# Convolution products of 256 columns computed in pieces of 64 columns

## What was changed

Each product whose width is 256 is issued as four matmuls of 64 columns, into four neighbouring column ranges of the same PSUM place. The weights of a tap are named anew in every call, so they are loaded for each piece. The 257-column products keep one matmul. The start flag is given to the first piece alone.

```diff
--- before.py
+++ after.py
@@ -1408,11 +1408,15 @@
                         taps = [OFF_TAPS + (9 * k + block) * BLOCK + i * D + m * P for i in range(4)]
                         if tap0:
                             taps = [OFF_E0 + k * D + m * P] + taps
+                        cuts = [(lo, V // 4) for lo in range(0, V, V // 4)] if width == V else [(0, width)]
                         for a, col in enumerate(taps):
                             for i, (w, v) in enumerate(((w_hi, seq_hi), (w_hi, seq_lo), (w_lo, seq_hi))):
-                                ins = nc.tensor.matmul(ps[:, bank, at:at + width], w[:, col:col + P], v[:, k, s, a:a + width],
-                                                       start=(k == 0 and a == 0 and i == 0),
-                                                       stop=(k == C - 1 and a == len(taps) - 1 and i == 2))
+                                for lo, n in cuts:
+                                    ins = nc.tensor.matmul(ps[:, bank, at + lo:at + lo + n], w[:, col:col + P],
+                                                           v[:, k, s, a + lo:a + lo + n],
+                                                           start=(k == 0 and a == 0 and i == 0 and lo == 0),
+                                                           stop=(k == C - 1 and a == len(taps) - 1 and i == 2),
+                                                           skip_group_check=len(cuts) > 1)
                             if k == C - 1 and a == len(taps) - 1:
                                 ins.then_inc(pe_c2, 1)
                             for f in between.pop((m, step), ()):
```

## What the kernel has to compute

```python
h = jnp.maximum(_layernorm(x, axis=-1), 0.0)
# layer 1, of h
xc = jnp.transpose(h, (0, 2, 1))
g = jax.nn.relu(_bn(_conv1d(xc, conv1_w, 0), ...))
g = _bn(_conv1d(g, conv2_w, 8), ...)                   # conv2_w: 256 x 256 x 17 taps
x_conv = jnp.transpose(jax.nn.relu(g + xc), (0, 2, 1))
...
gi = jnp.concatenate([x_conv, x_nmp], axis=-1) @ w_ih.T + b_ih
gh = h @ w_hh.T + b_hh
...
x = x + (1.0 - z) * nn_ + z * h
```

## Baseline

| | before |
|---|---|
| device time, median of 2 runs | 2396.22 us (2395.95 to 2396.5) |
| span of the profiled execution | 2395.5 us |
| PE busy | 2304.4 us, 96%, 15188 matmuls |
| PEld busy | 1505.2 us, 63%, 15188 loads |
| DVE, ACT, POOL busy | 1422.3, 874.8, 537.1 us |
| convolution products (L1413), busy | 699.2 + 698.3 + 698.1 us in 3 x 2560 matmuls |

### One profiled run, no edit

How to read it: one execution, slowest core, us unless ns; L and a number is a source line. 1 busy time by engine, 2 the same in 40 slices (tenths; PEclk the granted TensorE clock), 3 DMA queues, 4 the chain that set the end, 5 groups by cost and what they waited for, 6 DMA issues and landing times.

```text
span 2395.5 us, 41551 instructions
## 1 busy us (share of the span) xinstructions
PE 2304.4 (96%) x15188; PEld 1505.2 (63%) x15188; DVE 1422.3 (59%) x3077; ACT 874.8 (37%) x1538; POOL 537.1 (22%) x481
## 2 busy tenths in 40 slices
PE   6599999999999999999999999999999999999998
PEld 5475665747566485765747566574756647576673
DVE  6874664638467374745637465563846637474653
ACT  4342433324243332433334243332424333243431
POOL 1031221303122131311303122130312213131220
PEclk9799999999999999999999999999999999999998
DMA  5220211202121030211202021120211103021110
GB/s 194 88 61 27 67 58 45 71 11 88 36 63 62 11 98 18 85 40 46 71 18 93 23 73 53 44 72 18 85 33 63 62 11 98 18 85 40 38 51 27
DMA packets 68824, 134.53 MB, mean 56 GB/s; under 512 B 8438, under 2 KB 12150, under 8 KB 68598
## 3 DMA queue, kind: packets, MB, share of 16 engines
q1 hardware_dynamic: 65958, 128.96, 16.9%
q10 hardware_dynamic: 2640, 2.62, 0.3%
HBM read 114.32 MB, written 17.24 MB: 55 GB/s over the span
## 4 chain that ended last, share of the span: by engine, by line
issue 66%; POOL 18%; PE 11%; DVE 3%; ACT 1%; DMA 1%; POOLq 0%; SPq 0%; DVEq 0%; ACTq 0%
POOL a_lo L821 11%; PE ps L1413 4%; PE ps L1268 4%; POOL m_lo L817 3%; POOL a_hi L828 3%; PE ps L1361 2%; POOL rstd L811 1%; PE ps L508 0%; DVE w_lo L374 0%; PE ps L522 0%; PE ps L1346 0%; POOLq L820 0%; DMA w_raw<-in_weights 0%; DVE w_raw L388 0%; PE ps L557 0%
## 5 line engine op out<-in xcount | busy, mean ns | idle before, releaser
L1413 PE MATMUL ps<-seq_hi,w_hi 128*128 128x256 f16 (+1 forms) x2560 | 699.2, 273 | 0.2
L1413 PE MATMUL ps<-seq_hi,w_lo 128*128 128x256 f16 (+1 forms) x2560 | 698.3, 273 | 0.0
L1413 PE MATMUL ps<-seq_lo,w_hi 128*128 128x256 f16 (+1 forms) x2560 | 698.1, 273 | 0.0
L821 POOL TENSOR_TENSOR a_lo<-E,a_hi 128x512 f16<-128x512 f32 x256 | 310.4, 1215 | 697.6 <-ACT a_hi L886 697.4
L879 ACT ACTIVATE E<-ps,nsq 128x512 f32<-128x512 f32 x256 | 176.1, 688 | 484.3 <-PE ps L1346 348.6
L1094 DVE SCALAR_TENSOR_TENSOR E<-E,adj 128x512 f32<-128x512 f32 x256 | 203.6, 805 | 226.2 <-ACT E L879 226.0
L1413 PEld LDWEIGHTS ps<-seq_lo,w_hi 128*128 128x128 f16 x2560 | 250.2, 98 | 71.6
L828 POOL TENSOR_TENSOR a_hi<-h_hi,a_lo 128x512 f32<-128x512 f16 x64 | 85.7, 1339 | 930.9 <-ACT a_lo L947 930.9
L1413 PEld LDWEIGHTS ps<-seq_hi,w_hi 128*128 128x128 f16 x2560 | 249.4, 97 | 47.3 <-issue 2.1
L1413 PEld LDWEIGHTS ps<-seq_hi,w_lo 128*128 128x128 f16 x2560 | 249.1, 97 | 32.3
L1233 DVE SCALAR_TENSOR_TENSOR a_lo<-ps,a_lo 128x512 f32<-128x512 f32 x64 | 44.3, 692 | 372.5 <-PE ps L1268 369.2
(11 more groups left out here) (189 smaller groups left out, 3729.4 us busy)
## 6 DMA issues: line engine op xcount, KB each, us to landing
adj<-in_adj_t SPq DMA_DIRECT2D x256, 256.0 KB, 2.7
xrow<-in_x SPq DMA_DIRECT2D x16, 512.0 KB
tr<-in_x SPq DMA_DIRECT2D x32, 256.0 KB, 2.7
out<-c2f SPq DMA_DIRECT2D x32, 256.0 KB, 2.1
out<-tr SPq DMA_DIRECT2D x32, 256.0 KB, 2.4
xrow<-in_x SPq DMA_DIRECT2D x16, 484.0 KB
c2f<-in_x SPq DMA_DIRECT2D x32, 242.0 KB
w_raw<-in_weights SPq DMA_DIRECT2D x8, 512.0 KB, 4.8
```

The lines of the kernel that those rows point to most:

```text
L821: nc.gpsimd.tensor_tensor(a_lo[:, j % T], E[:, j % 2], a_hi[:, j % T], ALU.subtract).then_inc(pool_alo, 1)
L1413: ins = nc.tensor.matmul(ps[:, bank, at:at + width], w[:, col:col + P], v[:, k, s, a:a + width], start=(k == 0 and a == 0 and i == 0), sto ...
```

## Expected

The prediction took TensorE, 96% busy, to bound the kernel, and added 4608 x 8.4 ns = 39 us for the split products to 2396 us, giving 2435 us, range 2428 to 2650 us.

## Timing with the edit

New time over old: 1.028, so slower.

The kernel takes 2463.98 us (2460.75 to 2467.21, two runs) in place of 2396.22 us: 67.8 us more, a ratio of 1.028, 95% interval 1.0261 to 1.03. That is slower by more than 2%.

What follows compares the result with a forecast made beforehand.

Steps and rivals of the forecast that it cites:

- TensorE sets the end, and what the pieces add lands there in full: Convolution products on TensorE: 96% busy, products without a gap, no other engine's wait in between to absorb added time.
- A column costs 0.416 ns and a matmul 2.8 ns, so a piece of 64 takes 29.5 ns: Start-to-start step on TensorE, from 256 and 512 columns and 128-column transposes: 26.7 + 2.8 ns, if the line holds.
- Four pieces cost 118 ns, 8.4 ns more than one matmul, 39 us in all: Extra cost of splitting the 256-column products: 8.4 ns on each of 4608 matmuls, 39 us.
- The load fits under 29.5 ns: Weight load per 64-column piece: assumed, without certainty, to be turned round with its matmul in under 29.5 ns.
- The rival of 50 ns a pair and 2814 us: Loading or issuing a pair takes about 50 ns: four pieces 200 ns, 418 us more; no chance of its own given.
- Within 2% or slower by over 2%, at even chances: Chances for the whole kernel's time: within 2% 0.50, slower by over 2% 0.48, faster 0.02.
- The likeliest time, 2435 us: Whole kernel's forecast time: 2396 us before plus 39 us for the split products.

## Afterwards

### Why the prediction had the direction right and the size too small by 29 us

**The main cause.** Each 256-column product became four matmuls, 4608 became 18432, on an engine that is busy all the time. By the steps from start to start, about 31 us of the 67 us are what the three further matmuls of a product cost beside its columns, 2.3 ns each. The other 36 us are reads off a 16-byte boundary that go on inside the 16-byte line which the matmul before had just read; this text calls such a place a seam. With reads that all start on a 16-byte boundary, and everything else as in the changed kernel, the change cost 27.2 us (2425.3 against 2398.1 us in the same runs) in place of 67.8. So measured whole, the two parts are 27 and 41 us, and from the steps 31 and 36. The whole times also hold how long the granted clock was at its lower level (79 us in the profiled run before, 72 with the change, 60 with all reads aligned), and the steps do not.

- **TensorE sets the end, and what the pieces add lands there in full.** Right. TensorE's busy time rose by 63.4 us and the span of the profiled run by 63.5, and the pieces have 0.3 us of idle time before them. The steps of the pieces add 67.2 us; the 3.7 us between are time that the rest of the kernel took less in that run.
- **A column costs 0.416 ns and a matmul 2.8 ns, so a piece of 64 takes 29.5 ns.** Right for a piece whose read starts on a boundary: 29.1 ns. This was drawn from steps at 512, 256 and 128 columns, and it held at 64. The Trainium skill, page "TensorE: Matmul & The Clock Gate", section "Back-to-back issue gap", gives N / 2.4 + 2.5 ns as the gap of isolated matmuls of N columns at the 2.4 GHz level, from which an estimate for 64 is 29.2 ns, and the trace agrees. For a stream of loads and matmuls the same section gives about 81 ns at 128 columns and 131 at 512, and there the measurement decides otherwise: 56 and 216 ns, each with its own load. Below 64 the line ends: with pieces of 32 columns the step was 25.1 ns, and not 15.8 as by 2.5 ns over the columns. The Trainium skill, page "TensorE: Matmul & The Clock Gate", section "Wait — 56ns, not 53.3ns?", says that start-to-start never drops below about 25 ns, and that run agrees.
- **Four pieces cost 118 ns, 8.4 ns more than one matmul, 39 us in all.** This is the term that was mis-sized. (The 8.4 ns are against 109.6; against the 109.4 that the prediction reads they are 8.6, and 40 us.) The mean step was 31.0 ns, so four cost 124 ns, 14.6 ns more than the 109.6 of one, and 4608 x 14.6 = 67 us, beside 63.5 us of span and 67.8 us between the medians. The steps of the prediction came from matmuls of 256 and 512 columns and transposes of 128, none of which went on where the one before had stopped inside a line, so its line could hold no seam. It left the shifts of the taps out: they are 0 to 4 elements of 2 bytes, in rows of 520 bytes, and 3744 of the 4608 products start off a 16-byte boundary. There the first piece took 28.8 ns and the three behind it 32.4, where aligned pieces took 29.1. 3744 x (3 x 3.3 - 0.3) ns is 36 us, and the rest of the four steps, 4608 x (4 x 29.1 - 109.6), is 31 us; together 67.
- **The load fits under 29.5 ns.** Right, with little room: the floor of 25.1 ns leaves 4 ns. The rival of 50 ns a pair and 2814 us was wrong by a factor of two in the pair.
- **Within 2% or slower by over 2%, at even chances.** The likeliest time, 2435 us, stood on the near side of the border, the measured one on the far side, inside the range. What carried it over was the seams: with all reads aligned 27 us, or 1.2%, were measured, and with the same results but no seams 36 to 37 us, or 1.5 to 1.6%. That the measured time fell inside 2428 to 2650 us is partly luck. The upper part of the range was left open for a slow load, which did not come; neither the sum nor a rival had the seams.

**How firmly the seam is shown.** Three kernels with as many matmuls and loads and the same result as the changed one part it from the load and from the address. Beside 2398.1 us of the kernel before in the same runs, the time in the order 0, 128, 64, 192 was 2434.5 us. With the three products inside the pieces it was 2442.9, and of the pieces behind the first only the steps that go on in the row just read were slow in every case (33.1 ns against 28.8 for others from the same addresses). With the cuts moved to boundaries it was 2435.2. In the kernel with one matmul of 256 columns, aligned reads gave 2.8 us and no more. Where the output goes is no rival by itself: with all reads aligned the pieces wrote the same PSUM columns in the same order, at 29.2 ns a step. The Trainium skill, page "SBUF — State Buffer", section "Specifications (TRN2)", gives SBUF lines of 16 bytes, asks for two or more hits in a line for full bandwidth, and puts a penalty on each crossing into a new one. The size of the line agrees with what the traces show. No penalty for a crossing shows here: aligned reads of 64 columns take eight values from each line, cross seven times into a new one and kept to 29.2 ns, and with the other operand read in between, misaligned starts took 28.8 ns.

**What stays open.** The two kernels in which no line is shared between neighbouring pieces (the changed order, the moved cuts) were still 9 to 10 us slower than the one with all reads aligned. In the changed order about one step per product that starts off a boundary is slow. With cuts on boundaries it is the first piece: 57 to 63 columns took 30 to 33 ns. So taking the seams away gave back 31 us of the 41, and not all. What this second conflict is, no run here tells. It is also not shown what in the engine makes a shared line slow.

### What to carry to other kernels

Where TensorE is full, cost a split matmul by the step from start to start at the new width, and ask where each piece begins to read: where an f16 operand starts on a 16-byte boundary and is cut at multiples of 8 elements, a piece of 64 columns cost about 2.5 ns over its columns. Where it starts off a boundary, moving the cuts or the order of the pieces brought the cost from 68 us down to 36 or 37, and letting another operand's piece come in between to 45. From 25 to 39 columns a matmul with its own load cost 25 ns whatever its width, and by the columns' own pace (2.5 ns and 0.416 ns a column) that holds up to some 54 columns, an estimate, as no run lies between. So pieces of 32 columns cost 459 us where pieces of 64, cut in the same way, cost 37. A run of one form whose steps have two values is a sign to sort them by address before blaming the weights.

### What the runs showed of the hardware

- A pair of f16 load (128x128) and matmul can start every 25.1 ns (36864 pieces of 25 to 39 columns), although a load record lasts 96 ns there: loads overlap each other in the records. The 64-column matmul at the 2.4 GHz level, 29.2 ns, hides it.
- The step was 29.2 ns at 64 columns with aligned reads, 56 at 128 (the transposes), 109.2 at 256 with aligned reads and 216 at 512.
- A matmul of 64 columns that goes on reading inside the 16-byte line which its forerunner read last took 32.4 to 33.1 ns, and 28.8 to 29.1 where it does not.
- At 25 ns a step, 92 gaps between neighbouring pieces appeared that cost 43 us in all. The kernel with 64 columns had none over 60 ns.
